# Weights of a mixture of experts prepared by GpSimd while the attention's last heads run, and the routing arithmetic interleaved with the shared expert's steps

**Trace summary.** The page is one execution under the profiler, slowest core; times in us unless marked ns, Lnnn a source line. Parts: engine busy times, 40 slices in busy tenths (PEclk is TensorE's granted clock), DMA queues, the critical chain, the costliest instruction groups (busy, mean ns, idle before and its releaser), DMA issues. The chain is left out here.

```text
span 1001.7 us, 26008 instructions
## 1 busy us (share of the span) xinstructions
PE 890.0 (89%) x8765; PEld 665.3 (66%) x8765; DVE 774.6 (77%) x2081; ACT 760.7 (76%) x1997; POOL 758.1 (76%) x473
## 2 busy tenths in 40 slices
PE   3399999999999999999999999999973888699995
PEld 1267767776676777667676766767652666488885
DVE  4888789788878978888897888888865776356653
ACT  4489998998999899899989989998861565344442
POOL 3599889979988997998899799888400699535554
PEclk9699999999999999999999999999985998799998
DMA  7472333332233333223333322333304145322321
GB/s 267 101 130 65 90 87 77 82 93 65 65 91 87 82 78 92 65 65 92 83 79 86 88 65 65 94 87 82 80 23 147 59 128 158 87 30 43 46 42 11
DMA packets 74961, 84.08 MB, mean 84 GB/s; under 512 B 13264, under 2 KB 61392, under 8 KB 74576
## 3 DMA queue, kind: packets, MB, share of 16 engines
q1 hardware_dynamic: 68192, 78.19, 30.8%
q0 software_dynamic: 6640, 4.22, 3.0%
HBM read 18.43 MB, written 11.70 MB: 30 GB/s over the span
## 5 line engine op out<-in xcount | busy, mean ns | idle before, releaser
L508 ACT ACTIVATE probs<-masked,negmax 128x128 f32<-128x128 f32 (+3 forms) x512 | 290.2, 573 | 62.5 <-DVE negmax L683 61.7
L683 DVE CUSTOM_DVE_ANT_0 masked<-ps_s,causal,exp_down 128x128 f32<-128x128 f32 (+3 forms) x512 | 269.1, 544 | 46.1 <-PE ps_s L932 41.8
L691 DVE TENSOR_TENSOR pt_lo<-ps_pt,pt_hi 128x384 f16<-128x384 f32 (+1 forms) x384 | 229.8, 599 | 58.8 <-ACT pt_hi L517 54.8
L941 PE MATMUL ps_pt<-ident,probs 128*128 128x128 f32 x1280 | 218.1, 285 | 4.9 <-ACT probs L508 3.1
L932 PE MATMUL ps_s<-stack 128*128 128x128 f16 (+3 forms) x1024 | 203.1, 301 | 12.5 <-DVE wo_lo L809 12.3
L955 PEld LDWEIGHTS ps_o<-v_parts,pt_hi 128*128 128x128 f16 x2560 | 146.7, 98 | 85.9 <-DVE pt_lo L691 28.4
L517 ACT CAST pt_hi<-ps_pt 128x384 f16<-128x384 f32 (+1 forms) x384 | 197.4, 514 | 0.8 <-PE ps_pt L941 0.8
L389 POOL TENSOR_TENSOR rot<-prod 128x1024 f32<-128x1024 f32 x62 | 147.3, 2376 | 55.2 <-issue 52.7
L955 PE MATMUL ps_o<-v_parts,pt_hi 128*128 128x64 f16 x2560 | 163.8, 193 | 10.8 <-DVE pt_lo L691 10.8
L374 POOL TENSOR_TENSOR prod<-k_half,rope 128x1024 f32<-128x1024 f32 x64 | 150.9, 2379 | 16.9 <-ACT k_half L481 16.8
L955 PE MATMUL ps_o<-v_parts,pt_lo 128*128 128x64 f16 x1280 | 152.4, 193 | 0.0
(11 more groups left out here) (190 smaller groups left out, 1975.3 us busy)
## 6 DMA issues: line engine op xcount, KB each, us to landing
stack<-halves SPq DMA_DIRECT2D x512, 96.0 KB, 2.2
w_raw<-w_experts_dram SPq DMA_DIRECT2D x8, 768.0 KB, 5.0
routed<-zero_row SPq DMA_DIRECT2D x1, 2515.5 KB, 16.5
rows<-routed SPq DMA_DIRECT2D x39, 64.5 KB, 1.8
xn<-xn_t SPq DMA_DIRECT2D x9, 256.0 KB, 2.7
xt_all<-xt SPq DMA_DIRECT2D x9, 256.0 KB, 2.7
rope<-rope_dram SPq DMA_DIRECT2D x1, 2048.0 KB, 9.7
xt_raw<-xt_all SPq DMA_DIRECT2D x8, 256.0 KB, 4.8
```

Of the source, the lines that this page charges most:

```text
L508: last = nc.scalar.activation(probs[u][:, cols], masked[u][:, cols], ACT.Exp, bias=negmax[:, par, i, h:h + 1], scale=-1.0, accum_out=rowsu ...
L683: last = nc.vector.tensor_tensor_reduce(out=masked[u][:, cols], in0=ps_s[:, j % 2, cols], in1=causal[:, SEQ - P * (i + 1):], scale=exp_dow ...
L691: nc.vector.tensor_tensor(pt_lo[u][:, :, :].rearrange("p k q -> p (k q)"), ps_pt[:, j % 2, 0:len(UNITS[u]) * P], pt_hi[u][:, :, :].rearran ...
L941: last = nc.tensor.transpose(ps_pt[:, j % 2, k * P:(k + 1) * P], probs[u][:, k * P:(k + 1) * P], ident[:, :])
```

**Timings so far.**

- time, median of 3 runs: 1005.93 us (1005.55 to 1006.26)
- time of the profiled execution: 1003.52 us
- its span: 1001.7 us
- busy, share of the span: PE 89%, DVE 77%, ACT 76%, POOL 76%
- granted clock of PE, mean: 0.96 of full speed
- attention: up to about 761 us
- first product of the shared expert starts (half clock): 770.05 us
- counts part of the routing chain on DVE: 769.86 to 778.20 us
- transposed results of the shared expert, two batches in a row: 790.89 and 801.37 us
- POOL cast of 1024 columns in the attention, mean: 1.05 us

**Task.**

```python
def attn(x):                     # 16 heads, d_qk = d_v = 64, rotary, causal
    q, k, v = x @ Wq + bq, *split(x @ Wkv + bkv)
    return softmax(rope(q) @ rope(k).T / 8 + mask) @ v @ Wo + bo

def geglu(x, w1, w2, w3):        # 128 -> 512 -> 128
    return gelu(x @ w1) * (x @ w2) @ w3

x = x + attn(layernorm(x))
xf = layernorm(x).reshape(-1, 128)
idx = argmax(xf @ Wg, axis=-1)
shared = geglu(xf, w1s, w2s, w3s)
final = sum(where((idx == e)[:, None], geglu(xf, W1[e], W2[e], W3[e]), 0) for e in range(8))
x = x + shared + final
```

**Modification.**

- The attention's tiles that are no longer used in its last heads lie together at one side of the memory. The weights' raw and split tiles (`ws`, `we`) are laid over them, and `ws` and `we` stay for the mixture part.
- SyncE loads the shared matrix and the eight experts' matrices there: three before the stacks of the last group, two after its second head, four at the end.
- After its last rotary work, GpSimd makes the high and the low parts of the shared matrix and of six experts (`EARLY = 6`), and then goes on to the last layer norm's square root. Two experts are left for ScalarE and GpSimd during the shared steps.
- The routing chain keeps its order, but only three of its five scans come ahead of the shared expert's first multiplication. Two more follow it, and the rest is spread over the first four shared steps.
- The first two routed tiles' transposes and the first one's hidden products are put into the last two shared steps. All eight first tiles' rows are loaded there. `add_shared` and `turn_y` lose their empty first turn, which was only there for the order of the work.

```diff
+EARLY = 6
 # attention, memory
+    with ExitStack() as lent:
+        def early(name, shape, dt):
+            return lent.enter_context(nc.sbuf_tensor(name, shape, dt, side="right"))
+        wqk_hi = early("wqk_hi", [P, NG, 4, P], F16)
+        halves = [early(f"halves{i}", [P, 2, 4, SEQ], F16) for i in (1, 0)][::-1]
...
+    with nc.sbuf_tensor("we_raw", [P, 2, E, WALL], F32, side="right") as we_raw:
+        raw_experts = we_raw[:, 1, :, :]
+    we = far.enter_context(nc.sbuf_tensor("we", [P, 2, E, WALL], F32R, side="right"))
+    with nc.sbuf_tensor("ws_raw", [P, 2, WALL], F32, side="right") as ws_raw:
+        raw_shared = ws_raw[:, 1, :]
+    ws = far.enter_context(nc.sbuf_tensor("ws", [P, 2, WALL], F32R, side="right"))
 # attention, SyncE
+            def big_load(i):
+                dst, src = (raw_shared, w_shared) if i == 0 else (raw_experts[:, i - 1, :], w_experts[i - 1])
+                sp.dma_start(dst, src).then_inc(in_big[i], 16)
             def batch(b, last):
                 for hg in range(NG - 1 if last else NG):
+                    if last and hg == 2:
+                        sp.wait_ge(wsplit, len(w_pieces))
+                        for i in range(3):
+                            big_load(i)
                     for h in range(GROUP):
                         stack_head(NG * b + hg + 1, h)
+                        if last and hg == 2 and h == 1:
+                            for i in range(3, 5):
+                                big_load(i)
                     if hg == 2:
                         save_xn2(b)
+                if last:
+                    for h in range(GROUP):
+                        sp.wait_ge(stacked[h], 64 * NG * BATCH)
+                    for i in range(5, E + 1):
+                        big_load(i)
 # attention, GpSimd
+            def big_split(i):
+                hi, lo = (ws[:, k, :] if i == 0 else we[:, k, i - 1, :] for k in range(2))
+                raw = raw_shared if i == 0 else raw_experts[:, i - 1, :]
+                pool.wait_ge(in_big[i], 16)
+                nc.gpsimd.tensor_copy(hi, raw).then_inc(big_hi, 1)
+                pool.wait_ge(big_hi, i + 1)
+                for c in range(3):
+                    part = slice(c * INTER, (c + 1) * INTER)
+                    nc.gpsimd.tensor_tensor(lo[:, part], raw[:, part], hi[:, part].bitcast(F32), ALU.subtract).then_inc(big_lo, 1)
...
+            for i in range(1 + EARLY):
+                if i == 6:
+                    pool.wait_ge(chunk, chunk_at(BATCH - 1, 2, V23, True)[0] + 1)
+                big_split(i)
             rstd2_of(BATCH)
 # mixture, GpSimd
         for b in range(BATCH):
             spread_tile(QT * b)
-            pool.wait_ge(whi, b + 1)
-            w_low(b, 0)
...
+            if b < E - EARLY:
+                e = EARLY + b
+                pool.wait_ge(whi, b + 1)
+                w_low(e, 0)
...
+            else:
+                for t in range(1, QT):
+                    spread_tile(QT * b + t)
 # mixture, ScalarE
-        act.wait_ge(in_ws, 16)
-        nc.scalar.copy(ws_hi[:, :], ws_raw[:, :]).then_inc(wshi, 1)
-                    if c == 0:
-                        w_high(k, v)
+                    if c == 0 and EARLY + 2 * k + v < E:
+                        w_high(EARLY + 2 * k + v)
+                    if ending and c == CHUNK - 2:
+                        row_high(0, 0)
+                    if ending and c == CHUNK - 1:
+                        row_gelu(0, 0)
+                        row_high(1, 1)
 # mixture, VectorE
-        dve.wait_ge(wshi, 1)
-        nc.vector.tensor_tensor(ws_lo[:, :], ws_raw[:, :], ws_hi[:, :].bitcast(F32), ALU.subtract).then_inc(wslo, 1)
+                    if c == 0 and b > 0:
                         add_shared(b - 1)
+                    if s == 0:
+                        tile_counts()
+                    if s == 1:
+                        expert_ends()
+                    if s == 2:
+                        slots()
+                    if s == 3:
+                        owners()
+        link(V.tensor_copy(cum[0][:, :, :], counts))
+        for i in range(3):
+            scan(i)
         multiply(0, 0)
+        for i in range(3, SCANS):
+            scan(i)
         h_low(0, 0)
         multiply(1, 1)
 # mixture, TensorE
-        pe.wait_ge(wslo, 1)
         pe.wait_ge(sxl, 1)
         hidden(0, 0, 0)
         hidden(1, 0, 1)
-        pe.wait_ge(slotted, 2)
-        pe.wait_ge(zero, 1)
+                    if last and v == 1 and c == CHUNK - 2:
+                        pe.wait_ge(owned, 1)
+                        pe.wait_ge(wlo, E - EARLY)
+                        firsts.extend(expert(i) for i in range(2))
+                        turn_rows(0, 0, 0)
+                    if last and v == 1 and c == CHUNK - 1:
+                        row_hidden(0, 0, firsts[0])
+                        turn_rows(1, 0, 1)
```

More of the change, by code:

```diff
@@ L87, in end_chunk, with attention @@
     return m + 1 + i, (bank + 1 + i) % 2
-def attention(nc, ctx, x, wqk, wv, wo, bqk, bv, bo, tables, x_res, xn2, logits, xt2_all, zeros_to, consts):
+def attention(nc, ctx, x, wqk, wv, wo, bqk, bv, bo, tables, x_res, xn2, logits, xt2_all, zeros_to, consts, far, w_shared, w_experts):
     def sb(name, shape, dt):
@@ L97, in attention @@
     NG = GROUPS
[L99 to L102, removed]
+    E, WALL = EXPERTS, 3 * INTER
+    with ExitStack() as lent:
[3 more added lines that the diff above has]
+        halves = [early(f"halves{i}", [P, 2, 4, SEQ], F16) for i in (1, 0)][::-1]
+        rope = early("rope", [P, 2, 2, 2, SEQ], F32)
+        w_raw = early("aw_raw", [P, NG * (4 * P + GW)], F32)[:, :]
+        early("spare", [P, 2 * SEQ], F32)
+        wv_lo = early("wv_lo", [P, NG, GW], F16)
+        wv_hi = early("wv_hi", [P, NG, GW], F16)
+        xn = early("xn", [P, QT, EMB], F32)
+        xt_lo = early("xt_lo", [P, 2, SEQ], F16)
+        xt_hi = early("xt_hi", [P, 2, SEQ], F16)
+        wqk_lo = early("wqk_lo", [P, NG, 4, P], F16)
+        qa_half = early("qa_half", [P, SEQ], F32)
+        k_half = early("k_half", [P, 2, SEQ], F32)
+        rot = early("rot", [P, 2, 2, SEQ], F32)
+        prod = early("prod", [P, 2, 2, 2, SEQ], F32)
+    with nc.sbuf_tensor("we_raw", [P, 2, E, WALL], F32, side="right") as we_raw:
[4 more added lines that the diff above has]
+    ws = far.enter_context(nc.sbuf_tensor("ws", [P, 2, WALL], F32R, side="right"))
     wo_hi = sb("wo_hi", [P, 2 * NG, EMB], F16)
@@ L106, in attention @@
     wo_raw = xn2[:, :, :].rearrange("p t r -> p (t r)")[:, 0:2 * NG * EMB].rearrange("p (g m) -> p g m", m=EMB)
-    rope = sb("rope", [P, 2, 2, 2, SEQ], F32)
     bqk_s = sb("bqk_s", [P, NG, 4], F32)
@@ L124, in attention @@
     rstd = sb("rstd", [P, QT], F32)
-    xn = sb("xn", [P, QT, EMB], F32)
     stats2 = sb("stats2", [P, QT, 6], F32)
@@ L132, in attention @@
     wg_s = sb("wg_s", [P, EXPERTS], F32)
[L133 to L140, removed]
     stack = [sb(f"stack{h}", [P, 3, SEQ], F16) for h in range(GROUP)]
     v_parts = sb("v_parts", [P, 2, 2, QT, GW], F16)
-    w_raw = sb("aw_raw", [P, NG * (4 * P + GW)], F32)[:, :]
     w_sum = sb("w_sum", [P, 3], F32)
@@ L213, in attention @@
         stacked = [sem(f"stacked{h}") for h in range(GROUP)]
+        in_big = [sem(f"in_big{i}") for i in range(E + 1)]
+        big_hi = sem("big_hi")
+        big_lo = sem("big_lo")
         wsum = sem("wsum")
@@ L322, in _ @@
                 sp.wait_ge(sm, v)
+            for i in range(E + 1):
+                sp.wait_ge(in_big[i], 16)
         @block.gpsimd
@@ L443, in _ @@
                 batch(b, b == BATCH - 1)
+            def big_split(i):
[7 more added lines that the diff above has]
+                    nc.gpsimd.tensor_tensor(lo[:, part], raw[:, part], hi[:, part].bitcast(F32), ALU.subtract).then_inc(big_lo, 1)
+            pool.wait_ge(radd, 2 * NG * BATCH)
+            pool.wait_ge(rlo, 2 * NG * BATCH)
+            pool.wait_ge(kmul, 2 * NG * BATCH)
+            pool.wait_ge(qam, NG * BATCH - 1)
+            for i in range(1 + EARLY):
+                if i == 6:
+                    pool.wait_ge(chunk, chunk_at(BATCH - 1, 2, V23, True)[0] + 1)
+                big_split(i)
             rstd2_of(BATCH)
@@ L1067, in _, with mixture @@
             router(BATCH, end_chunk(5)[1])
-def mixture(nc, ctx, x_res, xn2, logits, xt2_all, routed, w_shared, w_experts, consts, out):
+    return ws, we, raw_experts
+def mixture(nc, ctx, x_res, xn2, logits, xt2_all, routed, ws, we, raw_experts, consts, out):
     def sb(name, shape, dt):
@@ L1080, in mixture @@
     PIECE = INTER // 2
[L1081 to L1084, removed]
+    ws_hi, ws_lo = ws[:, 0, :], ws[:, 1, :]
     we_hi, we_lo = we[:, 0, :, :], we[:, 1, :, :]
@@ L1110, in mixture @@
     gate, hid = acts[:, 0:2, :], acts[:, 2:4, :]
-    ws_raw = acts[:, 0:3, :].rearrange("p c w -> p (c w)")
     ht_hi = sb("ht_hi", [P, 2, INTER], F32R)
@@ L1122, in mixture @@
     ps_y = ctx.enter_context(nc.psum_tensor("ps_y", [P, 2, 512], F32))
```

(141 more changed lines are left out.)

**Predicted.** The prediction took GpSimd's 78.5 us of busy time to bound the shared stage, then TensorE's 9.1 us a batch. Its terms, 14 + 10 - 1 = 23 us of gain, gave 983 us, 8 times in 10 within 976 to 990.

**Effect.** Run time went down by 3.2%.

The changed kernel takes 973.99 us (median of 4 runs, 972.22 to 974.39), against 1005.74 us for the kernel before (median of 4). The ratio is 0.9681, 95% interval 0.9669 to 0.9693: 3.2% faster, 31.8 us. The profiled execution took 972.22 us, with a span of 970.4 us.

A forecast was written before the change was run, and what follows sets the result against it.

The forecast's parts named there:

- GpSimd sets the pace in the shared stage, and TensorE comes next: Stage 780 to 866 us: GpSimd's low halves and scatters set the pace; TensorE close behind, about 9.1 us a batch.
- The bound of the whole stretch: Stage 780 to 866 us: GpSimd's low halves and row scatters, 42.3 + 36.2 = 78.5 us of busy time.
- The splits fit into GpSimd's idle time: Before the last square root: seven matrices' splits make 36 us in the 40.47 us that GpSimd stands idle.
- the 1 us that was set aside for delays: Attention's last heads: 1 us allowed for the new splits' loads and for delays of these heads.
- The first multiplication comes at about 769 us: Start of the shared steps: without waiting for weights' load, splitting and whole routing chain, about 769 instead of 778.12 us.
- The postponed parts of the routing chain stretch the first batch: First shared batch: the postponed chain parts, about 6 us, stretch it to about 15 us.
- The pace is 9.1 us a batch: Shared steps after the first batch: run at TensorE's 9.1 us a batch, against some 10.5 before.
- The stretch to the first routed tile gains 10 us: First two routed tiles: work hidden ahead of the shared steps' end; 4 to 5 us of 15 stay, gain about 10.
- 14 was written where the terms made 14.6: Last shared low half: ends at 769 + 15 + 7 x 9.1 = 848 instead of 862.3 us, put down as 14 us sooner.

**Why the kernel became faster, and why the forecast was too small.**

**The main cause.** In the kernel before, GpSimd works on one track (32 row scatters and 48 low-half pieces of the eight experts) and TensorE on another (the shared steps). The routed tiles need the end of both. GpSimd's track ended at 867.35 us. Then came the landing of the last scatter and the load of the rows, and the first routed tile began at 869.76 us, with 882.75 us for its result. The change moves six experts' splits into 40.5 us in which GpSimd stood idle during the last heads. Its last scatter starts at 832.1 us instead of 865.6, ahead of TensorE's last shared step. With this part alone undone (all eight experts split during the shared steps again, everything else changed) the kernel took 1002.6 us (one run), so 28.6 of the 31.8 us were lost; TensorE stood still for 20.6 us before the first routed tile. With three of the six early it took 987.5 us (one run), with 9.1 us of standstill. The early start and the overlap of the tiles bring little (3.2 us in the kernel with none early) as long as GpSimd's track is the longer one. They are what TensorE's track needs for the gain to get this large, once GpSimd's is short. The reverse, relief of GpSimd without the earlier start, was not run. In the kernel before TensorE waited only 4.7 us for the rows, so relief alone had that wait to win, and what faster steps bring; the 28.6 us are its worth beside the earlier start, and the two do not add up as separate parts.

The forecast was 983 us (976 to 990), a gain of 23 us; measured were 974.0 us, a gain of 31.8 us. Point by point:

- *GpSimd sets the pace in the shared stage, and TensorE comes next.* Right as to which engine must be relieved, not quite as to how it acts. With all eight experts back in the shared steps, these ran on at 10.05 us a batch until about 847 us, and TensorE then waited 20.6 us for the rows. GpSimd did not gate the single steps, though its splits slowed them; its end gated the routed tiles. The bound of the whole stretch, 78.5 us of GpSimd's busy time, was the right one to look at.
- *The splits fit into GpSimd's idle time (36 us in 40.5).* Right, and well sized. Seven copies of 1.46 us and 21 subtractions of 1.27 us make 36.9 us, and the square root after them still waited 1.56 us for VectorE. Of the 1 us that was set aside for delays, about 0.4 was needed: with three experts early, at the same granted clock, the square root came at 752.56 us, and with six at 752.92. The loads took longer to land (7.3 us median against 5.0), while the median landing of the stacks stayed at 2.2 us.
- *The first multiplication comes at about 769 us.* It came at 767.2. Of the 1.8 us, 1.46 are there at the square root already, and these are not shown to be the change's (next section).
- *The postponed parts of the routing chain stretch the first batch by their whole 6 us, to 15 us.* This was the step that failed most. The forecast added VectorE's new work to TensorE's pace as if VectorE had no time of its own left. It had: it waited up to 0.69 us for ScalarE's high half in 20 of the 32 steps, 13.5 us in all. From the first multiplication to the last shared low half the forecast had 15 + 7 x 9.1 = 78.7 us, and 74.55 us were measured. Six batches in a row took 54.08 us, 9.01 each, so seven of them are 63.1 and 11.5 us are left for the first: 3.5 us less than forecast. With the whole chain put back ahead of the first multiplication the kernel took 977.7 us, 3.7 us more: the first multiplication came 4.5 us later after the square root, and the first batch got only 1.0 us shorter. So the parts cost the batch about 1 us and not 6. By the forecast's own numbers their placing was worth nothing.
- *The pace is 9.1 us a batch.* The mean of the six batches was 9.01, but that it fits is luck. It is two paces. While GpSimd still has low halves to make (two batches) it is 9.48 and 10.12 us, and later 8.39 to 8.70. The 9.1 was TensorE's busy time in a window in which GpSimd was splitting. (One batch of the kernel before took 14.3 us, 833.16 to 847.47: TensorE waited 3.15 us in it, behind ScalarE's waits of 1.72 us for an expert's weights and 1.03 us for the next input to land. No batch of the changed kernel has such a wait.)
- *The stretch to the first routed tile gains 10 us.* 10.7 were measured, but the forecast named the overlap alone. Without the overlap the kernel took 978.4 us, 4.4 us more. The other 6 us or so come from rows that were there when they were wanted: without the overlap, the first routed tile still began 1.8 us after the last shared low half, against 7.5 us in the kernel before. The forecast had the size of this term right and its cause by half.
- *The sum.* From 23 to 31.3 us of span: 1.8 (start), 3.5 (first batch), 0.6 (pace), 0.6 (14 was written where the terms made 14.6), 0.7 (last stretch) and 1.0 (the allowance; what was needed of it is in the first term) make 8.2.

**Why the splits are cheap in the attention and dear in the shared steps.** VectorE's groups between 785 and 847 us, first of the kernel before, then of the changed kernel between 803 and 838 us, when GpSimd only issues scatters (busy us, mean ns | idle before):

```profile
L1434 DVE TENSOR_TENSOR ht_lo<-acts,ht_hi 128x512 fp32r<-128x512 f32 x24 | 24.2, 1009 | 12.4 <-ACT ht_hi L1290 12.4
L1430 DVE TENSOR_TENSOR acts<-ps_h,acts 128x512 f32<-128x512 f32 x24 | 16.3, 680 | 0.4 <-ACT acts L1285 0.4
```

```profile
L1471 DVE TENSOR_TENSOR acts<-ps_h,acts 128x512 f32<-128x512 f32 x17 | 11.7, 689 | 0.1
L1475 DVE TENSOR_TENSOR ht_lo<-acts,ht_hi 128x512 fp32r<-128x512 f32 x16 | 11.0, 689 | 8.2 <-ACT ht_hi L1329 8.2
```

The subtraction that reads two tiles from SBUF takes 1009 ns in the mean while GpSimd alternates splits and scatters, and 689 ns beside scatters alone. One by one it is clearer: of the 32 in the kernel before, the 8 that overlap no low-half piece take 0.68 or 0.69 us, and the 24 others 1.05 us in the mean; in the changed kernel the 25 without overlap take 0.69 and the 7 with it 1.04. The multiplication, which reads one operand from PSUM, takes 680 and 689 ns: it is untouched. GpSimd's own 256-column pieces vary between 734 and 1223 ns in the shared steps of the changed kernel, and its 512-column pieces in the attention only between 1262 and 1277 ns. There, VectorE's frequent operations read PSUM, and they keep their times: from 715 to 752 us the 512-column `pt_lo` takes 692 ns before and after, with GpSimd idle before and splitting after. The Trainium skill says so too (SBUF — State Buffer, section "Who interferes with whom"): a VectorE instruction with two SBUF inputs contends with a GpSimd instruction that reads SBUF, and one with at most one SBUF input, outside the 2-port perf modes, does not. This case's traces agree, with 1009 against 689 ns and 680 against 689 ns. So moving the splits also takes them away from the VectorE operations of the shared steps that they lengthen.

This bears on the two paces of a batch too. ScalarE's copy of an expert's high half (1.47 us) leaves these steps as well, so it is a rival; but a batch without it, in which GpSimd still split, took 10.12 us in the changed kernel (793.17 to 803.29) and 10.30 in the kernel with three experts early (822.59 to 832.89), against 8.39 to 8.70 in the changed kernel without either. What such a batch waits for is the low half of the next batch's input, `fxt_lo`, a subtraction of two SBUF tiles too. It takes 1.27 us in both of these batches and 0.68 in the changed kernel after the splits, and TensorE waits for it. Timeline of the kernel with three early:

```profile
823.19 1.27 DVE L1406 TENSOR_TENSOR fxt_lo<-xt_raw,fxt_hi 128x512 fp32r<-128x512 f32 x1
...
823.84 2.35 POOL L1274 TENSOR_TENSOR we<-we_raw,we 128x256 fp32r<-128x256 f32 x2
...
824.51 0.50 PE L1563 MATMUL ps_h<-fxt_hi,ws 128*128 128x512 f32 x1 [1.30 <-DVE fxt_lo L1406]
```

No run changes this alone, so its share of the slower pace stays open.

**What to carry to other kernels.**

Where two engines work side by side towards one join, find the end of each track, not only the busiest engine in a window; relief of the longer track counts one for one until it crosses the other, and no further. Here the first three experts moved took 11.5 us out of TensorE's wait and the next three the last 9.1. With six, the last scatter starts 7 us before its rows are wanted, and its landing and the load take some 4 of them. A long wait costs more than itself: behind it the granted clock was 0.50, and the first routed result came 2.1 us later after its transpose than in the changed kernel. When small work is spread over the steps of a pipeline, charge only what its engine cannot put into its own waits, which is read from the idle times of that engine before its instructions. Side work of GpSimd is best placed where VectorE reads PSUM, and a pace that is to hold after the work has moved is read from a stretch without it.

**What was not expected of the hardware.**

The same attention code ends at different times, with TensorE's clock. The windows view of 744 to 752 us, during the last output products of the attention: the kernel before, the changed one, the one with the chain ahead, and the one with three experts early (columns: length, busy us of PE, PEld, DVE, ACT and POOL with their instructions, PEclk, DMA share, GB/s).

```profile
744.00:752.00 8.00, 5.60 (x18) 2.75 (x18) 2.73 (x5) 1.17 (x2) 0.00 (x0) 0.53 0.01 2
```

```profile
744.00:752.00 8.00, 3.88 (x30) 2.17 (x30) 4.78 (x11) 1.17 (x2) 7.28 (x6) 1.00 0.01 2
```

```profile
744.00:752.00 8.00, 5.50 (x26) 2.96 (x26) 3.77 (x7) 1.17 (x2) 7.69 (x7) 0.51 0.01 2
```

```profile
744.00:752.00 8.00, 3.52 (x24) 1.82 (x20) 4.78 (x13) 1.17 (x2) 0.00 (x0) 1.00 0.01 2
```

The granted clock is 0.53, 1.00, 0.51 and 1.00 (the lower level, 1.2 GHz, or the full 2.4 GHz), and the square root starts at 754.38, 752.92, 755.74 and 752.56 us. The second and the third kernel have the same attention part, and their square roots lie 2.8 us apart. So the 1.46 us that the changed kernel's profiled execution is ahead there cannot be put down to the change. What decides it stays open: in the 4 us before (740 to 744) TensorE was busy for 2.10 us in the execution of the kernel before, whose clock then fell, and for 2.35 us in that of the changed kernel, whose clock held, but for 2.72 us with the chain ahead, where it fell as well. No run was made to find out.
